# Between the router and the experts: when padding rows are written, and in which order the first two slots are loaded

## The edit

The addresses of the padding (`spare_u`) are computed directly after the totals are read instead of after four more steps. A semaphore of their own, `d_pad`, releases the eight padding writes; `d_exp` is waited for behind them. The up-projection weights of the second slot are no longer issued together with those of the first, but after the first slot's rows and its down-projection weights, and ahead of the second slot's rows.

```diff
-        d_exp, d_ch = sem("d_exp"), sem("d_ch")
+        d_exp, d_pad, d_ch = sem("d_exp"), sem("d_pad"), sem("d_ch")
...
-            sp.wait_ge(d_exp, 1)
+            sp.wait_ge(d_pad, 1)
             for e in range(E):
                 at = sp.value_load(spare_u[0:1, e:e + 1], min_val=0, max_val=E * CAP - R)
                 sp.dma_start(xs_d[bass.ds(at, R), :].rearrange("(p r) n -> p r n", p=128), zero[:, 0:R // 128, :])\
                   .then_inc(s_pad, 16)
...
+            sp.wait_ge(d_exp, 1)
             load_w12(0, 0)
-            load_w12(1, 1)
...
             def load_slot(p, k):
                 j, s = slot(p, k)
                 if isinstance(j, int) and j < 2:
+                    if j == 1:
+                        load_w12(j, s)
                     load_x(j, s, R)
                     load_down(j, s)
...
             cd(v.tensor_copy(count[:], psG[1][:, 256:256 + E]))
+            v.tensor_tensor(spare_u[:], count[0:1, :], expc[0:1, 0:E], ALU.add).then_inc(d_pad, 1)
...
-            v.tensor_tensor(spare_u[:], count[0:1, :], expc[0:1, 0:E], ALU.add)
```

## What the kernel has to compute

```python
h = tok(x)                                   # 64 x 37 x 256 patch tokens
h = concat([h, txt], 1)                      # 64 x 69 x 256
h = h + window_attention(layernorm(h))
u = layernorm(h)
g = u + attention(rms_norm(u, norm1_w))
z = rms_norm(g, norm2_w)
logits = z @ router_w + router_b             # 8 experts
topv, topi = top_k(logits, 2); topw = softmax(topv)
# each token through its two experts (256 -> 1024 -> 256), weighted by topw:
eo_e = ((z @ W2[e] + b2[e]) * silu(z @ W1[e] + b1[e])) @ W3[e] + b3[e]
h = h + g + sum_e comb[e] * eo_e
```

## The kernel as it stood

| what | value |
|---|---|
| time before, median of 3 | 1632.44 us (1631.14 to 1633.38) |
| the profiled execution's own time | 1634.56 us |
| its span, first to last instruction | 1632.8 us |
| TensorE busy | 1380.4 us, 85% of the span |
| DMA engines busy, 886 to 898 us | about 100%, 345 to 411 GB/s |
| VectorE reads the totals (L1824) | at 862.99 us |
| last entry of the slot table written (L1881) | at 872.05 us, 0.15 us long |
| TensorE idle ahead of the first slot's transposes | 37.19 us |

### One profiled run, no edit

How to read it: one execution, slowest core, us unless ns; L and a number is a source line. 1 busy time by engine, 2 the same in 40 slices (tenths; PEclk the granted TensorE clock), 3 DMA queues, 4 the chain that set the end, 5 groups by cost and what they waited for, 6 DMA issues and landing times.

```text
span 1632.8 us, 31537 instructions
## 1 busy us (share of the span) xinstructions
PE 1380.4 (85%) x9638; PEld 1208.2 (74%) x9638; DVE 1251.8 (77%) x2563; ACT 905.8 (55%) x2498; POOL 453.9 (28%) x614
## 2 busy tenths in 40 slices
PE   6778776766369999996850999999999999999997
PEld 4455443333259888885740999999999999999997
DVE  0478999999858887884754788888888888888885
ACT  1223233232136666663531778778787787877875
POOL 1125544455410000000575122222222222222222
PEclk9898876666569999997975899999999999999998
DMA  4477865556311111112546577677776777867763
GB/s 157 116 190 193 206 147 117 124 124 134 93 31 37 35 32 34 33 30 67 171 152 235 164 226 234 202 236 214 216 244 200 233 220 204 258 199 226 228 203 90
DMA packets 170880, 255.21 MB, mean 156 GB/s; under 512 B 26350, under 2 KB 122748, under 8 KB 170620
## 3 DMA queue, kind: packets, MB, share of 16 engines
q1 hardware_dynamic: 156300, 234.24, 47.5%
q0 software_dynamic: 14448, 19.35, 6.9%
HBM read 201.40 MB, written 52.14 MB: 155 GB/s over the span
## 4 chain that ended last, share of the span: by engine, by line
PE 55%; DVE 19%; DMA 7%; POOL 6%; issue 6%; SPq 5%; ACT 1%; POOLq 0%; DVEq 0%; ACTq 0%
PE bank L989 28%; PE bank L1017 13%; DVE mem L1547 4%; POOL xs_d L1436 3%; DVE mem L1549 3%; DVE mem L1526 3%; DVE sc L1528 3%; PE bank L677 2%; SPq L541 2%; DMA erow<-in_emb 2%; PE bank L799 2%; DMA a_d<-mem 2%; PE bank L819 1%; PE bank L778 1%; SPq L534 1%
## 5 line engine op out<-in xcount | busy, mean ns | idle before, releaser
L989 PE MATMUL bank<-xmh,w12h 128*128 128x256 f32 (+1 forms) x1344 | 379.2, 282 | 1.4 <-DVE xml L1887 1.4
L989 PE MATMUL bank<-xmh,w12l 128*128 128x256 f32 (+1 forms) x1344 | 379.5, 282 | 0.0
L989 PE MATMUL bank<-xml,w12h 128*128 128x256 f32 (+1 forms) x1344 | 379.4, 282 | 0.0
L989 PEld LDWEIGHTS bank<-xmh,w12h 128*128 128x128 f32 x1344 | 259.1, 193 | 1.8 <-DVE xml L1887 1.8
L989 PEld LDWEIGHTS bank<-xml,w12h 128*128 128x128 f32 x1344 | 259.1, 193 | 0.0
L989 PEld LDWEIGHTS bank<-xmh,w12l 128*128 128x128 f32 x1344 | 259.0, 193 | 0.0
L1461 POOL DMA_INDIRECT out_rows<-mem,idm x77 | 123.9, 1609 | 441.8 <-ACT mem L1316 393.5
L1283 ACT ACTIVATE mem<-bank,mem 128x256 f32<-128x256 f32 (+1 forms) x336 | 153.2, 456 | 158.8 <-issue 105.6
L1887 DVE TENSOR_TENSOR w12l<-w,w12h 128x512 fp32r<-128x512 f32 x336 | 218.3, 693 | 29.4 <-ACT w12h L1303 29.4
L1911 DVE SCALAR_TENSOR_TENSOR mem<-bank,mem 128x256 f32<-128x256 f32 (+1 forms) x336 | 154.2, 459 | 109.6 <-ACT mem L1283 109.6
L1303 ACT CAST w12h<-w 128x512 fp32r<-128x512 f32 x336 | 191.8, 624 | 35.2 <-DMA w<-in_w 35.2
(11 more groups left out here) (206 smaller groups left out, 2830.9 us busy)
## 6 DMA issues: line engine op xcount, KB each, us to landing
w<-in_w SPq DMA_DIRECT2D x84, 1024.0 KB, 6.9
w3s<-in_w SPq DMA_DIRECT2D x42, 1024.0 KB, 6.3
mem<-qkv_d SPq DMA_DIRECT2D x34, 768.0 KB, 8.9
qkv_d<-mem SPq DMA_DIRECT2D x70, 192.0 KB, 2.7
mem<-xs_d SPq DMA_DIRECT2D x35, 258.0 KB, 3.1
mem<-in_xp SPq DMA_DIRECT2D x19, 384.0 KB
mem<-in_b SPq DMA_DIRECT2D x42, 128.0 KB, 5.9
us_d<-mem SPq DMA_DIRECT2D x35, 128.0 KB, 2.4
```

Source lines behind the costliest of these rows:

```text
L989: last = pe.matmul(ps, w[c], x[c], start=(q == 0), stop=(q == len(parts) - 1))
```

## On the chip

About level: a run takes 0.46% less time than it did.

| | before | after |
|---|---|---|
| time, median (lowest to highest), 5 runs each | 1633.14 us (1631.14 to 1636.96) | 1625.74 us (1623.6 to 1628.48) |
| ratio | | 0.9954, 95% interval 0.9936 to 0.9972 |
| the profiled execution's own time | 1634.56 us | 1626.52 us |
| its span | 1632.8 us | 1624.7 us |
| VectorE reads the totals | 862.99 us | 862.28 us |

The kernel became 7.4 us faster; the interval of the ratio makes this 4.6 to 10.5 us. The whole difference of the two spans, 8.1 us, lies ahead of the first expert product; behind it both kernels take the same time. 0.71 us of it lies ahead of the totals, in code that the change doesn't touch. Over the six executions profiled in this study the totals were read at 861.10 to 864.77 us, so stretches are compared from that moment on.

The account below looks back on a forecast made before the run. TensorE waits for the scatter's last store and row load; everything behind is TensorE-bound. Store 4.6 us earlier, rows 7.3 us, a few tenths expected lost: 1632.4 - 7.2 = 1625.2 us, range 1621.5 to 1629.5.

Parts of the forecast that it names:

- The padding moves to the start of the stretch: Ahead of the experts: padding starts about 1 us after the counts are known, near 864.4 instead of 873.2, ending near 873.1.
- The second slot's weights leave the queues ahead of the rows: Ahead of the first expert product: the second slot's 2 MB of weights go behind the first rows.
- The last store lands in the ordinary 2.7 us, the row load in 2.9: End of the scatter: store lands at 888.45, 4.6 us earlier; row load at 892.7 instead of 900.0, 7.3 us.
- The first weights are in by 882 to 885, and their split hides behind the scatter: First slot: 2 MB follow the padding at about 874, in before 894.20; ScalarE's 4.25 us split and VectorE's are hidden.
- A few tenths are lost to a late down-projection weight: Experts part: a down-projection weight that comes late takes a few tenths of the 7.3 us gain.
- The sum: Whole kernel: 7.3 us gained on the path, a few tenths expected lost; 1632.4 - 7.2 = 1625.2 us.
- Everything behind only shifts: Behind the first rows' arrival: all is bound by TensorE and only moves earlier, 1632.4 - 7.2 = 1625.2 us.
- The way to the other side: First slot's up-projection: late second weights stop in-order ScalarE, costing 11 us or more, about 1636 us; chance of slower 0.03.

## Afterwards

### Why the prediction was right

The forecast was 1625.2 us, and 1625.74 us was measured. That the two are only 0.5 us apart is in part luck, since the five times of the changed kernel spread over 4.9 us, and with two more runs the kernel before stands at 1633.14 instead of 1632.44 us; the mechanism is what the runs bear out. The main cause of the gain: ahead of the experts, TensorE waits for the last indirect store to land and then for the first slot's rows, and both transfers used to share the DMA engines with 2 MB of padding and 4 MB of weights. The change takes that traffic out of their way, and they land in 2.44 and 2.74 us instead of 7.30 and 5.58. That is 7.70 us, and the first expert product starts 7.62 us earlier counted from the moment at which VectorE reads the experts' totals.

- *The padding moves to the start of the stretch, from 873.2 to about 864.4 us.* Right; it was issued from 863.66 to 872.45. It fills a stretch in which the DMA engines were 29% busy before and are 87% busy now. With this part alone the kernel took 1629.27 us against 1634.38 us, and the product started 4.3 us earlier.
- *The second slot's weights leave the queues ahead of the rows.* Right. With this part alone the kernel took 1632.3 us against 1634.38 us, and the product started 2.7 us earlier. The parts add up to 7.0 us, and together they give 7.6. These positions come from one profile of each kernel.
- *The last store lands in the ordinary 2.7 us, the row load in 2.9.* Right within 0.3 us, 2.44 and 2.74 us. The 2.9 had no row behind it (the median of the row loads before was 3.1 us); with 3.1 the forecast would have been 1625.4 us. The fast store needs both parts: with the padding early and the second weights still in front, it took 5.72 us, and with the weights deferred and the padding late 6.8 us. With 1.8 MB of useless writes added to the changed kernel it took 5.6 us again, the start was 3.2 us later, and the kernel took 1630.87 us against 1634.38 us. The added writes leave the order of padding and weights as it is, and the store was issued at the same moment, 22.8 us behind the totals; so it is the bytes in the queues that slow it, and not the order in which SyncE issues. The Trainium skill, DMA: Bandwidth & Descriptors, in the section "Issuing engines are not separate DMA queues", says that transfers issued by different engines end up on the same 16 DMA engines and interleave. The trace agrees: with only the second slot's weights, issued by SyncE, put back in front, the store of GpSimd took 5.72 us instead of 2.44. The same page of the Trainium skill, in the section "Anatomy of one DMA — SWDGE (gpsimd) path", fits a transfer issued by GpSimd with 2.0 us plus the bytes over 436 GB/s, which makes an estimate of 2.3 us for a store of 129 KB. The trace agrees where the queues were nearly empty, 2.44 us, and not where they were full, 7.30 us.
- *The first weights are in by 882 to 885, and their split hides behind the scatter.* Too early: 885.76, which is 12.4 us behind their issue at 873.40, where 8 to 11 were assumed. The padding ahead of them and the stores beside them had not drained: 0.93 busy from 873 to 885. This mis-sized step cost nothing, because the weights' path had 2.3 us of slack (weights at 23.5 plus 6.2 against 32.0 us). It was close to costing something. The split ended at 891.3, behind the last store's landing at 887.56, and was hidden by the row load, which landed at 891.67.
- *A few tenths are lost to a late down-projection weight.* They weren't: from its first product to the end of its down-projection the first slot took 20.04 us, before 20.07. The sum had taken 0.1 us for this.
- *Everything behind only shifts.* Right: 730.2 us before, 730.4 us after.
- *The way to the other side, second weights that take over 20 us and stop ScalarE.* It did not come: they were issued at 892.83 and took 10.2 us in the median of the two loads. ScalarE began their split at 905.97 and did not wait for them.

What the prediction did not say is that two paths, rows and first weights, ended only 2.2 us apart before. The first expert product can't start until 6.2 us behind the arrival of the weights, because the rows' own split stands behind theirs; that gives 37.4 us behind the totals (arrival at 31.2) against the 39.6 us at which it started. With the deferral alone the rows came 3.2 us earlier and the start only 2.7, since the weights' split had become the last to end. The greater reason why neither part alone gives the whole gain is the last store, which is fast only with both.

### What to carry to other kernels

When a wait ends with a short transfer that takes two or three times its usual time, look at what else is in the DMA queues at that moment, and whether all of it is needed by then: defer what is used last, and issue what must be done anyway in a stretch in which the DMA engines are idle. Swapping two transfers that are both needed may only change which one is late; with the weights put ahead of a late padding the row load was issued 31.9 us behind the totals, and with the weights behind it 31.0 us. Count every path into the first product before and after the move, since the second one may be only 2 us behind.

### What the runs showed of the hardware

GpSimd's pace of issuing indirect stores, one per 1.26 to 1.27 us, did not react to the load of the DMA engines, only the landing of the last store did, from 2.4 us with the engines 40% busy and falling to 7.3 us with the engines full. A timeline of GpSimd alone doesn't show this contention.

A landing can come over 1 us behind the last transfer of the DMA engines. With the second slot's weights deferred and the padding issued behind the first slot's, the engines were 0.01 busy from 891 to 892, and the last padding write landed at 892.40, the last store at 892.2.

The first slot's up-projection took 13.86 us in the changed kernel and the second's 11.52 us. TensorE had been idle for 29.6 us ahead of its transposes, and the granted clock was 0.50 from 864 to 898, the lower level of 1.2 GHz, and 1.00, 2.4 GHz, from 902 to 908. With the longer idle time of the kernel before, 37.2 us, it cost the same (13.87 against 11.52 us). The changed kernel in stretches (the third number from the end is the granted clock):

```profile
894.00:898.00 4.00, 3.71 (x17) 3.71 (x18) 0.23 (x1) 0.70 (x1) 0.00 (x0) 0.50 0.98 265
898.00:902.00 4.00, 4.00 (x32) 4.00 (x31) 2.87 (x7) 3.85 (x9) 0.00 (x0) 0.87 1.02 409
902.00:908.00 6.00, 6.00 (x53) 6.00 (x52) 5.38 (x13) 4.87 (x12) 0.63 (x3) 1.00 0.81 260
```
